# A pipeline over batches of 256 tokens instead of tiles of 128, in a kernel of attention, shared experts and routed experts

### What is the reference?

```python
kx = modulated_linear(x, s, k_aff_w, k_aff_b, k_w, k_b).reshape(B, N, 16, 16)   # q = k = v = kx
scores = einsum('bnhd,bnjd->bnhj', kx, kx) / 4.0       # 16 x 16 heads, token by token
out = einsum('bnhj,bnjd->bnhd', softmax(scores), kx).reshape(B, N, F)
hidden = modulated_linear(out, s, o_aff_w, o_aff_b, o_w, o_b)      # 8192 x 256
logits = hidden @ router_w.T                           # 16 experts, top 1
score = sigmoid(top value)
routed = down_e(up_e(hidden * score) * silu(gate_e(hidden * score)))   # 256 wide, expert e of the token
shared = silu(hidden @ shared_gate_w.T) * (hidden @ shared_up_w.T) @ shared_down_w.T   # 1024 wide
return x + shared + routed
# modulated_linear: weights scaled by a style per batch, and normalised per output column
```

### What does the change do?

The unit of the pipeline becomes a batch of 256 tokens. The gate and up products take the weights as the stationary operand and y as the moving one, so the hidden activations come out as features by tokens and need no transpose; there are eight blocks of 128 hidden features. Keys are laid out for both tokens of a pair in one transpose, and ScalarE writes the copies that are zeroed for the other parity (`keys_apart`, `values_apart`). The score products have 16 columns with a stationary operand of 32 x 32, and are issued in two runs of 64; the value products are 64 for a batch, with 64 columns. Probabilities are divided by their sum before the value product instead of after it. y, its halves, `base` and `ys` have one buffer each for a batch. The first batches are issued in an order of their own. Ranks are counted for each batch. The list of routed tiles is made with one tile per partition, its counts by a product with ones, and transposed back to one partition; this and the split of the first routed weights stand inside the last batch's period.

```diff
-CHUNK = 512
-TILES = CHUNK // P
-CB = CHUNK // SEQ
-NCHUNK = TOKENS // CHUNK
+TILES = BT
 Q = 4
-PAIRS = 16
+PAIRS = 32
...
+            def gram(m, half):
+                if half == 0:
+                    wait(pe, "keyT_ready", m + 1)
+                    wait(pe, "s_taken", m)
+                    wait(pe, "ys_ready", BT * (m - 1))
+                    pe.sem_inc(sem("products_passed"), 1)
+                for r in range(PAIRS // 2 * half, PAIRS // 2 * (half + 1)):
                     for q in range(Q):
-                        last = mm(ps_s[32 * q:32 * q + HEADS, 32 * pr:32 * pr + 32],
-                                  keysum[32 * q:32 * q + 32, HEADS * pr:HEADS * (pr + 1)],
-                                  keyT[32 * q:32 * q + 32, 32 * pr:32 * pr + 32],
+                        rows_ = slice(32 * q, 32 * q + 32)
+                        last = mm(ps_s[rows_, HEADS * r:HEADS * (r + 1)],
+                                  keyT[rows_, r, :, :].rearrange("p h s -> p (h s)"),
+                                  kT[rows_, HEADS * r:HEADS * (r + 1)],
                                   start=True, stop=True, tile_position=(32 * q, 32 * q), skip_group_check=True)
                 last.then_inc(sem("gram_done"), 1)
-            def attend(n):
-
-                wait(pe, "probT_ready", n + 1)
-                wait(pe, "val_ready", n + 1)
-                wait(pe, "o_taken", n)
-                pe.sem_inc(sem("products_passed"), 1)
-                for pr in range(PAIRS):
+            def attend(n, half):
+                if half == 0:
+                    wait(pe, "probT_ready", n + 1)
+                    wait(pe, "val_ready", n + 1)
+                    wait(pe, "o_taken", BT * n)
+                    pe.sem_inc(sem("products_passed"), 1)
+                for r in range(8 * half, 8 * half + 8):
                     for q in range(Q):
-                        last = mm(ps_o[32 * q:32 * q + HEADS, 32 * pr:32 * pr + 32],
-                                  probT[32 * q:32 * q + 32, 32 * pr:32 * pr + HEADS],
-                                  val[32 * q:32 * q + 32, 32 * pr:32 * pr + 32],
+                        rows_ = slice(32 * q, 32 * q + 32)
+                        last = mm(ps_o[rows_, 64 * r:64 * r + 64], probT[rows_, 32 * r:32 * r + 32],
+                                  val2[rows_, r, :, :].rearrange("p a e -> p (a e)"),
                                   start=True, stop=True, tile_position=(32 * q, 32 * q), skip_group_check=True)
                 last.then_inc(sem("av_done"), 1)
 
...
+            def shared_in(b, j):
+                if j == 0:
+                    wait(pe, "y_lo_ready", b + 1)
+                wait(pe, "hid_ready", JT * b + j - 1)
+                for h in range(2):
+                    lo = h * F + j % JG * P
+                    for k in range(KT):
+                        for n, (w, a) in enumerate(((gu_hi_w, y_hi), (gu_hi_w, y_lo), (gu_lo_w, y_hi))):
+                            last = mm(ps_gu[j % 2][:, h * F:(h + 1) * F], w[:, j // JG, k, lo:lo + P], a[:, k, :],
+                                      start=(k == 0 and n == 0), stop=(k == KT - 1 and n == 2))
+                last.then_inc(sem("gu_done"), 1)
+            def shared_out(b, j):
+                wait(pe, "hid_lo_ready", JT * b + j + 1)
+                if j == 0:
+                    wait(pe, "base_ready", b)
+                for t in range(BT):
+                    for n, (a, w) in enumerate(((hid_hi, down_hi), (hid_hi, down_lo), (hid_lo, down_hi))):
+                        last = mm(ps_acc[:, t * F:(t + 1) * F], a[:, j % 2, t * P:(t + 1) * P], w[:, j, :],
+                                  start=(j == 0 and t == 0 and n == 0), stop=(j == JT - 1 and t == BT - 1 and n == 2),
+                                  skip_group_check=True)
+                last.then_inc(sem("down_done"), 1)
+            def count_tiles():
+                pe.wait_ge(sem("more_ready"), 1)
+                mm(ps_k[:, HALF:HALF + EXPERTS], ones[:, :], more[:, :], start=True, stop=True)\
+                    .then_inc(sem("tiles_counted"), 1)
+            def turn_starts():
+                pe.wait_ge(sem("starts_ready"), 2)
+                for n in range(2):
+                    last = nc.tensor.transpose(ps_k[0:1, n * P:n * P + ROUTED], starts[0:ROUTED, n:n + 1],
+                                               ident[0:ROUTED, 0:ROUTED])
+                last.then_inc(sem("starts_turned"), 1)
+
...
+            def period(b, after=True, attend_on=True, gram_on=True, project_on=True, next_rank=False, listing=False,
+                       late_project=False):
+                n, m = b + 1, b + 2
+                shared_in(b, 0)
+                shared_in(b, 1)
+                if late_project:
+                    wait(pe, "ys_ready", BT)
+                    project(2)
                 if after:
+                    shared_out(b - 1, 7)
+                if listing:
+                    count_tiles()
                 if attend_on:
+                    attend(n, 0)
+                shared_in(b, 2)
+                if not listing:
+                    route_rank(b)
+                if attend_on:
+                    attend(n, 1)
+                shared_out(b, 0)
+                shared_in(b, 3)
+                if gram_on:
+                    gram(m, 0)
+                shared_out(b, 1)
+                if listing:
+                    turn_starts()
+                shared_in(b, 4)
+                if gram_on:
+                    gram(m, 1)
                 if attend_on:
                     turn(n)
+                shared_out(b, 2)
+                shared_in(b, 5)
                 if attend_on:
                     out_linear(n)
+                shared_out(b, 3)
+                shared_in(b, 6)
+                if attend_on:
+                    route_in(n)
+                shared_out(b, 4)
+                shared_in(b, 7)
+                if listing:
+                    first_rows()
+                shared_out(b, 5)
                 if project_on:
+                    project(m + 1)
+                shared_out(b, 6)
+                if next_rank:
+                    route_rank(b + 1)
+            project(0)
+            gram(0, 0)
+            gram(0, 1)
+            project(1)
             pe.wait_ge(sem("turner_in"), 48)
+            attend(0, 0)
+            attend(0, 1)
+            gram(1, 0)
+            turn(0)
+            gram(1, 1)
+            out_linear(0)
+            route_in(0)
             pe.wait_ge(sem("weights_hi"), 3 * SPLITS)
             pe.wait_ge(sem("weights_lo"), 3 * SPLITS)
+            period(0, after=False, late_project=True)
+            with pe.Fori(1, BATCH - 3) as b:
+                period(b)
+            period(BATCH - 3, project_on=False)
+            period(BATCH - 2, gram_on=False, project_on=False, next_rank=True)
+            period(BATCH - 1, attend_on=False, gram_on=False, project_on=False, listing=True)
+            shared_out(BATCH - 1, 7)
...
+            def keys_apart(m):
+                wait(act, "kT_ready", m + 1)
+                wait(act, "gram_done", 2 * m)
+                for s in range(2):
+                    ins = nc.scalar.activation(keyT[:, :, :, s], kT[:, :].rearrange("p (r h) -> p r h", h=HEADS),
+                                               ACT.Copy, scale=parity[:, s:s + 1])
+                ins.then_inc(sem("keyT_ready"), 1)
+            def values_apart(m):
+                wait(act, "valT_ready", m + 1)
+                wait(act, "av_done", 2 * m)
+                for s in range(2):
+                    ins = nc.scalar.activation(val2[:, :, s, :], valT.rearrange("p (r e) -> p r e", e=BT * D),
+                                               ACT.Copy, scale=parity[:, s:s + 1])
+                ins.then_inc(sem("val_ready"), 1)
 
...
+            def hid_high(b, j):
+                wait(act, "hid_ready", JT * b + j + 1)
+                wait(act, "down_done", JT * b + j - 1)
+                nc.scalar.activation(hid_hi[:, j % 2, :], hid[:, j % 2, :], ACT.Copy).then_inc(sem("hid_hi_ready"), 1)
 
...
+            def period(b, after=True, attend_on=True, gram_on=True, routed_next=False):
+                n, m = b + 1, b + 2
+                if after:
+                    silus(b - 1, 7)
+                    hid_high(b - 1, 7)
+                silus(b, 0)
+                ys_copy(b)
+                hid_high(b, 0)
+                silus(b, 1)
+                if gram_on:
+                    keys_apart(m)
+                hid_high(b, 1)
+                silus(b, 2)
+                hid_high(b, 2)
+                silus(b, 3)
+                hid_high(b, 3)
+                silus(b, 4)
+                if attend_on:
+                    aT_copy(n)
+                hid_high(b, 4)
+                silus(b, 5)
+                if attend_on:
+                    yT_copy(n)
+                hid_high(b, 5)
+                if gram_on:
+                    values_apart(m)
```

(243 more changed lines are left out.)

677 lines of the change are left out of this document (203 added, 474 removed).

### What does the profiler show before the change?

How to read it: one execution, slowest core, us unless ns; L and a number is a source line. 1 busy time by engine, 2 the same in 40 slices (tenths; PEclk the granted TensorE clock), 3 DMA queues, 4 the chain that set the end, 5 groups by cost and what they waited for, 6 DMA issues and landing times.

```text
span 1327.4 us, 56976 instructions
## 1 busy us (share of the span) xinstructions
PE 1217.2 (92%) x22390; PEld 1017.8 (77%) x22391; DVE 1007.4 (76%) x2338; ACT 689.6 (52%) x1488; POOL 260.5 (20%) x251
## 2 busy tenths in 40 slices
PE   4689999999999999999999999999999749999996
PEld 3577788878888887888888878888887637788875
DVE  5777777777877777778777877777876547888885
ACT  2445544545555555455555555455554416666764
POOL 0400000000000000000000000000000137777775
PEclk9999999999999999999999999999999959999999
DMA  5012221121111121111121112111121014454442
GB/s 173 29 55 62 61 68 59 59 51 59 51 59 53 65 72 51 59 51 59 51 65 53 59 51 73 60 61 51 59 75 42 26 37 118 125 147 138 143 137 55
DMA packets 80452, 93.77 MB, mean 71 GB/s; under 512 B 21228, under 2 KB 64400, under 8 KB 80404
## 3 DMA queue, kind: packets, MB, share of 16 engines
q1 hardware_dynamic: 68004, 63.71, 15.4%
q0 software_dynamic: 12400, 29.42, 7.5%
HBM read 58.89 MB, written 36.29 MB: 72 GB/s over the span
## 4 chain that ended last, share of the span: by engine, by line
PE 34%; DVE 33%; issue 14%; POOL 6%; DMA 5%; ACT 5%; DVEq 1%; SPq 1%; POOLq 0%; ACTq 0%
PE bank L490 7%; PE bank L545 6%; PE bank L465 4%; POOL sb_arena L373 4%; PE bank L476 4%; PE bank L564 3%; DVE sb_hid_lo L1023 3%; PE bank L554 3%; DVE sb_arena L988 3%; DVE sb_arena L981 3%; DVE sb_arena L962 3%; DVE sb_rowmax L978 3%; ACT sb_arena L715 3%; PE bank L509 3%; DVE sb_z L990 3%
## 5 line engine op out<-in xcount | busy, mean ns | idle before, releaser
L761 ACT ACTIVATE sb_silu<-bank 128x256 f32<-128x256 f32 x256 | 98.2, 384 | 398.2 <-PE bank L545 397.1
L362 POOL DMA_INDIRECT slot_table<-sb_tokid,sb_slot x64 | 62.9, 982 | 953.7 <-DVE sb_hid L1018 875.6
L545 PE MATMUL bank<-sb_gu_hi_w,sb_y_hi 128*128 128x512 f32 x512 | 211.7, 413 | 5.6 <-POOL sb_down_lo L349 5.6
L545 PE MATMUL bank<-sb_gu_lo_w,sb_y_hi 128*128 128x512 f32 x512 | 204.0, 398 | 0.0
L545 PE MATMUL bank<-sb_gu_hi_w,sb_y_lo 128*128 128x512 f32 x512 | 203.4, 397 | 0.0
L564 PE MATMUL bank<-sb_down_hi,sb_hid_hi 128*128 128x256 f32 x512 | 169.6, 331 | 8.1 <-DVE sb_base L1088 6.0
L564 PE MATMUL bank<-sb_down_lo,sb_hid_hi 128*128 128x256 f32 x512 | 145.2, 284 | 0.0
L564 PE MATMUL bank<-sb_down_hi,sb_hid_lo 128*128 128x256 f32 x512 | 144.8, 283 | 0.0
L1023 DVE TENSOR_TENSOR sb_hid_lo<-bank,sb_hid_hi 128x256 fp32r<-128x256 f32 x256 | 106.9, 417 | 35.7 <-ACT sb_hid_hi L767 35.5
L1018 DVE TENSOR_TENSOR sb_hid<-bank,sb_silu 128x256 f32<-128x256 f32 x256 | 107.4, 420 | 33.5 <-ACT sb_silu L761 23.1
L554 PEld LDWEIGHTS bank<-sb_consts,sb_hid 128*128 128x128 f32 x512 | 64.3, 141 | 88.5 <-DVE sb_hid L1018 36.3
(11 more groups left out here) (139 smaller groups left out, 2620.8 us busy)
## 6 DMA issues: line engine op xcount, KB each, us to landing
sb_arena<-in_xT SPq DMA_DIRECT2D x32, 256.0 KB, 2.7
sb_base<-in_x SPq DMA_DIRECT2D x32, 256.0 KB, 3.4
sb_e_gu<-in_gate_up SPq DMA_DIRECT2D x16, 512.0 KB, 4.2
routed_rows<-sb_ys SPq DMA_DIRECT2D x32, 256.0 KB
y_rows<-sb_ys SPq DMA_DIRECT2D x32, 256.0 KB
routed_rows<-sb_base SPq DMA_DIRECT2D x32, 256.0 KB, 2.3
sb_e_down<-in_down SPq DMA_DIRECT2D x16, 256.0 KB, 3.6
sb_arena<-demod_rows SPq DMA_DIRECT2D x31, 128.0 KB, 3.3
```

Of the source, the lines that this page charges most:

```text
L362: pool.indirect_dma_start(slot_table[:, :], bass.IndirectOffsetOnAxis(slot[:, t:t + 1], 0), tokid[:, t:t + 1], None, bounds_check=TABLE - ...
L545: last = mm(ps_gu[g % 2][:, :], a[:, par, k, :], w[:, k, g, :], start=(k == 0 and n == 0), stop=(k == KT - 1 and n == 2))
L761: nc.scalar.activation(silu[:, g % 2, :], ps_gu[g % 2][:, 0:F], ACT.Silu)\
```

### How long did it take before?

| what | value |
|---|---|
| time, median of 3 runs | 1329.06 us (1326.43 to 1330.29) |
| profiled execution: its own time, its span | 1329.27 us, 1327.4 us |
| TensorE busy (PE) | 1217.2 us, 92% |
| its weight loads (PEld) | 1017.8 us, 77% |
| VectorE busy (DVE) | 1007.4 us, 76% |
| ScalarE busy (ACT) | 689.6 us, 52% |
| GpSimd busy (POOL) | 260.5 us, 20% |
| granted TensorE clock, share of full | 0.984 |

### What did the forecast say?

TensorE was taken to bound the loop over tiles: 3.5 us less of 31.4 per batch, over 31 batches about 108 us, plus 18 us at the end, so 1329 - 108 - 18 = 1203 us; range 1170 to 1250 us.

### Faster or slower?

New time over old: 0.8882, so faster.

The kernel after takes 1181.26 us (median of 4 runs, 1178.87 to 1201.73) against 1329.67 us (1326.43 to 1330.64) before: ratio 0.8882, 95% interval 0.8858 to 0.8905, 148 us less. The run of 1201.73 us was in a slower state and is left out of the ratio. The forecast was 1203 us, in a range of 1170 to 1250 us.

What follows compares the result with a forecast made beforehand.

Steps and rivals of the forecast that it cites:

- The transposes of the hidden activations: In each batch on TensorE: sixteen transposes go, 1.7 us, and with them an estimated 0.5 us of waits.
- the rival: Follow-up without the transposes: VectorE's load causes the waits, which move before the down products; about 1275 us; no chance given.
- The value products: In each batch on TensorE: half as many instructions with twice the columns, from 3.3 to an estimated 1.7 us.
- The gate and up products: In each batch on TensorE: 96 products of 256 columns instead of 48 of 512, 0.2 us more.
- The projections of keys and output: In each batch on TensorE: not named in the prediction, entered as a change of 0.
- The end: At the end of the tiles: list made on 128 partitions under the last batch, 18 us of TensorE's idle time go.
- The start: Before the loop over tiles: counted as unchanged.
- The strongest way to the other side: Between batches: single-buffered y forms a chain, 4.5 us open in each of 31 batches, 1343 us; chance of slower 0.08.
- the small terms: In each batch on TensorE: the ranking runs twice as often, another 0.1 us.

### Why was the prediction right, and what it mis-sized?

The kernel is 148 us faster (1329.7 to 1181.3 us, ratio 0.888) because TensorE, which bounds the loop over batches, has less to do in a batch and no longer waits there: 31.58 us became 27.43 us, and 32 such batches are 133 us. Of the 4.15 us, 1.7 are the transposes, 1.4 the waits before them, and 1.0 the value products. That was the forecast's mechanism, with 3.5 us a batch, 31 batches and 1203 us in all.

- **The transposes of the hidden activations were forecast as the largest term, 1.7 us of work and 0.5 us of waits.** The trace shows 1.70 us gone, and 1.4 us of waits: 0.95 us that it calls idle and 0.44 us hidden behind the ends of the gate and up products ahead. With these transposes alone left out of the kernel before, it took 1258.9 us against 1331.1 us, 70 to 72 us less, and every wait for VectorE in the loop went (16.5 us of 600 before). That VectorE's load, 78% of the loop, made these waits was the rival; with the transposes out its share rose to 83% and TensorE did not wait for it. The forecast names no row for its 0.5 us; there were two waits a batch, 41 in 19 batches, of up to 0.5 us each beyond the hidden part. This is the term that was most mis-sized, by 0.9 us a batch, 29 us.
- **The value products were forecast to halve from 3.3 us, by half the number of instructions; they fell from 3.05 to 2.05 us.** Twice the columns are not free. With the products of the kernel after split again into twice as many of 32 columns, the two groups took 2.78 us and the batch 0.75 us more. The step from "half as many" to "half the time" is the one that failed here, by 0.6 us a batch, 19 us.
- **The gate and up products were forecast at 0.2 us more, as twice as many of half the width; they came out equal, 11.85 and 11.83 us.** The price per record was read rightly: 48 records 0.233 us apart are 11.2 us and 96 records 0.118 us apart 11.3 us, nearly 0.2 us more. What hides it is mainly the 0.44 us of waits that stand in the figure before.
- **The projections of keys and output were forecast as unchanged; they fell from 3.96 to 3.08 us.** Most of that is no gain. 0.38 us moved into the first down record behind each group, and 0.37 us were edges toward the score and value products, where the last record of a projection took 0.20 instead of 0.11 us or 0.31 instead of 0.22; these edges now fall on the shared products. With the output projection issued as twice as many products of half the width, the batch took 0.07 us more, so the width is a small part too. What is left beside the terms named above came out 0.2 us less in sum, where 0.1 us more was forecast.
- **The end was forecast at 18 us; it gave about 28.** The gap from the last shared product to the first routed one fell by 15.9 us, and the last two batches by 12.6 us more than two of the loop. The forecast put its 18 us down to the tile list alone. With the list still made on 128 partitions but behind the last batch, the time from the last batch's first product to the first routed one was 31.8 us, against 28.8 to 29.7 us with the list inside it and 54.7 us before. So the list's place is worth 2 to 3 us. The rest has several parts: fewer waits, less attention work left in the last batches (13.7 us became 4.9, where two batches of the loop would have lost 3), and products that before ran at a granted clock of 0.50. What the 128 partitions are worth by themselves, and what the order of loads, was not run apart.
- **The start was forecast as unchanged; it costs 10.5 us.** The first shared product starts at 58.0 us instead of 47.5, since a whole batch has to pass the attention first: TensorE spends 22.1 us there on attention instead of 13.7. And 3.1 us more are waited right after it for the keys of batch 2. Part of this is the same work that is missing at the end.
- **The strongest way to the other side was a chain between batches, from exponentials over y and its halves to the first hidden block, open for 4.5 us in each.** It is covered: from 200 to 850 us TensorE waits for no other engine, and one stall of 0.5 us is all its idle time.

So the time within the range rests on a mechanism that was right and on errors that went against each other, which was luck. A batch gave 0.65 us more than forecast (waits 0.9 and the small terms 0.3 more, values 0.6 less), 21 us, and there are 32 and not 31 of them, 4 us; the end gave 10 us more; the start took 14 us back.

The issue of scores and values in two groups each did not help: with one group each the batch took 26.90 us instead of 27.43, and no wait for another engine appeared. The kernel took 1176.1 us, a ratio of 0.885 to the kernel before instead of 0.888, and the intervals of the two ratios overlap.

The Trainium skill, page "TensorE: Matmul & The Clock Gate", section "Back-to-back issue gap", puts a floor of about 25 ns under the distance between products of 1 to 64 columns that are issued by themselves. This trace goes below it for products spread over four row groups, each of which shows as two records: 64 products of 16 columns start within 1.19 us, 19 ns each. 32 products of 64 columns start within 1.03 us, 32 ns each, and do not. For streams like these the measured distance is the one to use.

### What carries over to other kernels?

In a loop where one engine is always busy, count its groups as well as its instructions: price each group by the distance from its start to the start of the next, together with the first record behind it, so that the edges are in the sum, and merge groups of a kind when nothing waits for the first half. Look for waits also in the distance to the next start, not only in what the trace calls idle. A step that only changes the layout between two products costs its own time and the waits for what it reads; choosing which operand is stationary can remove both. When a pipeline's unit is doubled, add the longer filling at the start, and take off what is missing at the end.

### What did the runs show of the hardware?

- Going from full-size products to products on 32 x 32 parts of the array and back costs about 0.2 us: the last full-size record ahead took 0.20 us instead of 0.12, the first behind 0.22. Going from a projection (plain float32, two records a product) to the shared experts' products of split halves costs nothing in sum: 0.19 us less at its end and 0.19 us more in the first record behind. Merging two groups of 64 records of value products and two of 128 records of scores saved 0.53 us a batch.
- Products on 32 x 32 parts of the array follow neither their number nor their columns alone: 64 records of 64 columns took 1.03 us, 128 of 32 columns 1.39 us, 128 of 16 columns (scores) 1.19 us.
- Near the end of the batches of the kernel before, TensorE stood idle for 6 us and then for 15 us, and the granted clock was 0.50 from 1060 to 1065 us and from 1070 to 1090 us, the lower of its two levels (1.2 and 2.4 GHz). Records of 512 columns then started 0.43 us apart instead of 0.23.
- Executions of nearly the same code differ in their first 100 us: with one group each of scores and values, and with split value products, the same point of the work came 7 and 12 us later (116.1 and 121.4 us against 109.2). Their granted clock from 30 to 60 us was 0.67 and 0.64, that of the kernel after 0.94. The clock there does not explain it: the kernel after run again had 0.67 and reached that point at 108.4 us.
